# Local attention: the 32 previous tokens' values and weights spread over two partition groups

## The edit

The 32 previous tokens of heads 0 to 7 go to partitions 64 to 95 of `v_prev` and `band_prev`, those of heads 8 to 15 to partitions 96 to 127. The second set of matmuls takes its rows from the group of its head, and goes through the heads in the order 0, 1, 8, 9, 2, 3, 10, 11, and so on. Each of the two copies becomes two DMAs of half the data (11 DMAs for a tile where there were 9), and the semaphore counts follow.

```diff
+    PREV_ROWS = (slice(64, 96), slice(96, 128))
+    PREV_ORDER = [8 * half + 2 * j + o for j in range(4) for half in range(2) for o in range(2)]
+    BAND_IN = 9 * 16
+
+    def by_half(x, half):
+        return x.rearrange("p (o j) t -> p o j t", o=2)[:, :, 4 * half:4 * half + 4, :]
...
-                        eng.dma_start(v_prev[u][P - WIN:P, :], v_sb[u][P - WIN:P, :]).then_inc(v_carried, 16)
+                        for half in range(2):
+                            eng.dma_start(v_prev[u][PREV_ROWS[half], half * 512:(half + 1) * 512],
+                                          v_sb[u][P - WIN:P, half * 512:(half + 1) * 512]).then_inc(v_carried, 16)
...
-                            to = band[u][32 * w - 32:32 * w, w, :, :] if w else band_prev[u][96:128, :, :]
-                            eng.dma_start(to, prev_t[r, :, :]).then_inc(band_ready, 16)
+                            if w:
+                                eng.dma_start(band[u][32 * w - 32:32 * w, w, :, :], prev_t[r, :, :]).then_inc(band_ready, 16)
+                            else:
+                                for half in range(2):
+                                    eng.dma_start(by_half(band_prev[u][PREV_ROWS[half], :, :], half), by_half(prev_t[r, :, :], half)).then_inc(band_ready, 16)
...
-                        for h in range(HEADS):
+                        for h in PREV_ORDER:
                             r, at = place(h)
-                            mm = eng.matmul(op[r:r + 64, h // 2, 0:WIN], v_prev[p][96:128, h * DH:(h + 1) * DH],
-                                            band_prev[1 - p][96:128, at, :],
-                                            start=False, stop=True, skip_group_check=True, tile_position=(96, r))
+                            rows = PREV_ROWS[h // 8]
+                            mm = eng.matmul(op[r:r + 64, h // 2, 0:WIN], v_prev[p][rows, h * DH:(h + 1) * DH],
+                                            band_prev[1 - p][rows, at, :],
+                                            start=False, stop=True, skip_group_check=True, tile_position=(rows.start, r))
```

More of the change, by code:

```diff
@@ L1235, in _ @@
                     slot(n, n % 2, 2)
-                eng.wait_ge(v_carried, 16 * TILES)
+                eng.wait_ge(v_carried, 32 * TILES)
                 for b in range(BATCH):
@@ L1308, in attended @@
                     def attended():
-                        eng.wait_ge(band_ready, 128 * (n - 2))
+                        eng.wait_ge(band_ready, BAND_IN * (n - 2))
                         eng.wait_ge(v_evac, 2 * (n - 2))
-                        eng.wait_ge(v_carried, 16 * (n - 3))
+                        eng.wait_ge(v_carried, 32 * (n - 3))
                         def place(h):
@@ L1532, in values @@
                             if c == 0 and g:
-                                eng.wait_ge(v_carried, 16 * (n - 2))
+                                eng.wait_ge(v_carried, 32 * (n - 2))
                             eng.wait_ge(v_ready, 2 * (n - 1) + c + 1)
```

## The program it belongs to

```python
def local_attention(q, k, v):              # 16 heads of 64, windows of w = 32 tokens
    bq, bk, bv = (t.reshape(b, h, n // 32, 32, 64) for t in (q, k, v))
    def look(t):                           # each window sees itself and the window before it
        p = jnp.pad(t, ((0, 0), (0, 0), (1, 0), (0, 0), (0, 0)))
        return jnp.concatenate([p[:, :, :nw], p[:, :, 1:]], axis=3)
    bk2, bv2 = look(bk), look(bv)
    sim = jnp.einsum('bhwie,bhwje->bhwij', bq, bk2) * 8.0
    sim = jnp.where(mask, -jnp.finfo(sim.dtype).max, sim)
    attn = jax.nn.softmax(sim, -1)
    out = jnp.einsum('bhwij,bhwje->bhwie', attn, bv2)
    return out.reshape(b, h, n, d)

for i in range(6):
    x = attn_layer(shift_tokens(x), Wqkv[i], q_scale[i], k_scale[i], Wo[i]) + x
    x = ffn_layer(shift_tokens(x), g[i], bln[i], W1[i], b1[i], W2[i], b2[i]) + x
```

## The kernel as it stood

| | |
|---|---|
| median of 3 runs | 5879.48 us (5873.65 to 5885.23) |
| the profiled execution's own time | 5873.94 us |
| its span in the profile | 5872.2 us |
| first and last start of line 1323 | 2255.7 and 5799.2 us |
| TensorE matmul busy | 4768.2 us (81%) |
| VectorE busy | 4184.1 us (71%) |
| ScalarE busy | 2929.4 us (50%) |
| GpSimd busy | 2687.4 us (46%) |
| granted TensorE clock, mean of the span | 0.922 |

### Its profile

The page is one execution under the profiler, slowest core; times in us unless marked ns, Lnnn a source line. Parts: engine busy times, 40 slices in busy tenths (PEclk is TensorE's granted clock), DMA queues, the critical chain, the costliest instruction groups (busy, mean ns, idle before and its releaser), DMA issues. The chain is left out here.

```text
span 5872.2 us, 149075 instructions
## 1 busy us (share of the span) xinstructions
PE 4768.2 (81%) x55030; PEld 3126.4 (53%) x55030; DVE 4184.1 (71%) x5662; ACT 2929.4 (50%) x4796; POOL 2687.4 (46%) x1428
## 2 busy tenths in 40 slices
PE   3754777654888857999999899998999899999995
PEld 2533444431334425666666666666666666666664
DVE  4354111143665658999999889898998898999995
ACT  0001222212554435666666666666666666666663
POOL 0000000011000017777777677776767677777772
PEclk8665889876999978999999999999999999999997
DMA  0000000103111011111211121112111121111111
GB/s 21 0 9 0 28 29 24 32 20 62 22 27 27 12 43 47 36 36 36 62 36 36 36 58 36 35 36 49 49 36 33 41 56 33 34 40 40 37 37 48
DMA packets 154626, 202.75 MB, mean 35 GB/s; under 512 B 42073, under 2 KB 80867, under 8 KB 152815
## 3 DMA queue, kind: packets, MB, share of 16 engines
q1 hardware_dynamic: 154512, 201.17, 14.6%
HBM read 63.67 MB, written 11.53 MB: 13 GB/s over the span
## 5 line engine op out<-in xcount | busy, mean ns | idle before, releaser
L1818 POOL TENSOR_TENSOR d_rnorm<-d_sq_clip,neg_half 128x32 f32<-128x32 f32 x192 | 1048.7, 5462 | 70.9 <-DVE d_sq_clip L1650 70.4
L1808 POOL TENSOR_TENSOR d_qk_swap<-d_qk_raw,d_rot 128x512 f32<-128x512 f32 x768 | 960.7, 1284 | 15.2 <-ACT d_qk_raw L1493 14.1
L1267 PE MATMUL d_pair<-d_wqkv,d_xin 128*128 (+1 forms) x1536 | 756.0, 616 | 91.9 <-DVE d_probs L1671 39.3
L99 POOL TENSOR_TENSOR ln_post_rstd<-ln_post_var,neg_half 128x8 f32<-128x8 f32 x16 | 26.6, 1661 | 1586.4 <-DVE ln_post_var L80 1586.4
L961 DVE TENSOR_REDUCE c_mx<-c_ps 128x1 f32<-128x512 f32 (+3 forms) x768 | 396.9, 554 | 266.7 <-PE c_ps L812 260.5
L1795 POOL TENSOR_TENSOR d_probs<-d_probs,d_prec 128x1024 f32<-128x1024 f32 x192 | 368.9, 1921 | 466.6 <-DVE d_prec L1682 466.6
L1279 PE MATMUL d_pair<-ident,d_qk_part 128*128 128x128 f32 x3072 | 430.4, 279 | 140.7 <-DVE d_qk_part L1661 137.7
L1279 PEld LDWEIGHTS d_pair<-ident,d_qk_part 128*128 128x128 f32 x3072 | 358.4, 143 | 322.2 <-issue 242.8
L1632 DVE TENSOR_TENSOR d_qk_part<-d_qk_raw,d_rot 128x1024 f32<-128x1024 f32 x384 | 471.8, 1229 | 47.2 <-issue 34.3
L939 ACT ACTIVATE c_pt<-c_ps 128x512 f32<-128x512 f32 (+1 forms) x640 | 330.5, 557 | 290.7 <-PE c_ps L827 286.6
L1493 ACT ACTIVATE d_qk_raw<-d_pair 128x512 f32<-128x512 f32 x768 | 424.7, 592 | 96.8 <-PE d_pair L1267 96.5
(11 more groups left out here) (248 smaller groups left out, 9509.0 us busy)
## 6 DMA issues: line engine op xcount, KB each, us to landing
d_band<-d_own_t SPq DMA_DIRECT2D x768, 64.0 KB, 2.0
d_band<-d_prev_t SPq DMA_DIRECT2D x576, 64.0 KB, 2.0
d_v_prev<-d_v SPq DMA_DIRECT2D x192, 128.0 KB, 2.3
b_w<-in_L_ffn_w SPq DMA_DIRECT2D x64, 256.0 KB, 3.4
d_band_prev<-d_prev_t SPq DMA_DIRECT2D x192, 64.0 KB, 2.0
d_wqkv<-in_L_ffn_Wqkv SPq DMA_DIRECT2D x6, 1536.0 KB, 8.9
c_qp<-c_q_scratch SPq DMA_DIRECT2D x96, 64.0 KB
c_kp<-c_k_scratch SPq DMA_DIRECT2D x96, 64.0 KB
```

The lines of the kernel that those rows point to most:

```text
L1267: eng.matmul(bank(QK_AT[u][c]), xin[p][:, :], wqkv[:, bass.ds(par, 1), c * 512:(c + 1) * 512].rearrange("p l n -> p (l n)"), start=True, s ...
L1808: mm = eng.tensor_tensor(qk_swap[:, which, :, out:out + hd], qk_raw[:, which, :, src:src + hd], rot[:, bass.ds(par, 1), which, 1, bass.ds( ...
L1818: eng.tensor_tensor(rnorm[:, :], sq_clip[:, :], neg_half[:, 0:2 * HEADS], ALU.pow).then_inc(rn_ready, 1)
```

## A guess before measuring

The prediction took VectorE's chain to bound a pair of slots, with TensorE nearly full too. Of 96 us saved on TensorE over 192 tiles, most would become waits and 10 us remain: 5869 us, between 5842 and 5886.

## On the chip

The kernel now needs 0.98% less time.

The changed kernel takes 5822.16 us (5821.53 to 5828.70, 4 runs) where the kernel before takes 5881.40 us: a ratio of 0.9902 (95% interval 0.9888 to 0.9916), 59 us less. The profiled execution took 5821.53 us, its span is 5819.6 us (5872.2 before), and the mean granted TensorE clock is 0.923 (0.922 before). The lines of the rows grow by 12 or 13, so the same number can stand for two lines: 1267 is now 1279, 1279 is 1291, 1323 is 1336, 1516 is 1529, 1632 is 1645, 1661 is 1674, 1671 is 1684, 1713 is 1726, 1789 is 1802.

What follows compares the result with a forecast made beforehand.

Steps and rivals of the forecast that it cites:

- The cut of the set: Second part of `attended` on TensorE, local layers: 1.12 us to about 0.6 with two row groups, some 0.5 us a tile.
- The pace given for the old set: Second part of `attended` before the change: 32 records in 1.12 us, 33 ns each; the scores take 11.6 ns a record.
- TensorE would give the time back as waits: TensorE, local layers: saved time, 96 us over 192 tiles if all on the path, mostly lengthens waits of 0.53, 0.37, 0.91 us.
- `attended` is not in that loop: Local layers: VectorE's chain through rotated queries and keys, turns and output projection closes the slot pair's cycle, without the attention matmuls.
- only 10 us would be left of the gain: Stretches without slack, at a lower clock or at the pipeline's edges, were counted as the remaining gain: 10 us.
- earlier copies on ScalarE pull VectorE's chain forward: Strongest way to more gain: ScalarE's copies come earlier and VectorE's chain with them, for 5840 us or less.
- The two added copies cost little: SyncE queue: about 0.6 us per added DMA; if late, VectorE's transposes wait 0.2 us more in 96 pairs, about 5899 us.

## Afterwards

### Why the prediction was wrong

The main cause of the 59 us: the second set of attention matmuls in the odd slot, cut from 1.12 to 0.67 us, stood at the head of a chain of work on ScalarE that sets when VectorE starts its rotary product in the next, even slot. The product started 0.16 us earlier, and by that it also came clear of GpSimd's power, with which it had collided. With the two partition groups in the odd slots alone the kernel kept all of the gain (5828.09 us, ratio 0.9902); with them in the even slots alone it took 5893.03 us, slightly more than before (ratio 1.0016).

- The cut of the set was sized right: 0.6 us were estimated, 0.67 us were measured. The pace given for the old set, 33 ns a record, should be 35 (1.12 us over 32 records); nothing hung on it.
- That TensorE would give the time back as waits was right as far as it went. Its waits for VectorE's normalised queries and keys grew from 128.4 to 152.9 us, those for VectorE's scores minus maximum from 32.5 to 73.8 us. For the even slot, the conclusion held: with that slot's set alone cut to 0.67 us the kernel gained nothing.
- The step that failed is "`attended` is not in that loop", that is, that the attention matmuls lie off the chain that sets the length of a pair of slots (an even and an odd one), so that only 10 us would be left of the gain. It was judged by what TensorE does next. The result of the set goes to ScalarE, which stood idle 2.33 us for it after the odd slot's set, then worked 5.3 us without a gap, up to the copies of the raw queries that VectorE's rotary product needs. That product showed a gap of only 0.08 us, so VectorE seemed to be bound by itself; in fact its sequencer got the semaphore late and spent 0.5 us on register work for addresses. Of the 0.45 us saved, 0.16 us a pair went through, some 12 us in the 61 pairs that had no collision.
- More came from something that the prediction didn't look at. In most pairs of the kernel before, the rotary product and GpSimd's small power started within some 10 ns of each other. When the power got through first, in 0.70 us where it otherwise took 1.78, GpSimd ran ahead, and its 1.9 us product then held up a `tensor_scalar` of VectorE; such a pair took 37.56 us instead of 36.55. The trace before had 22 such pairs away from the edges of layers, which lost 24.8 us with the change: some 3.5 us by the first effect (0.16 us each), some 21 us by the end of the collision. Delaying the power by 0.2 us in the kernel before, by a register address computed ahead of it, brought 5838.09 us against 5867.97 (ratio 0.9943).
- The prediction did name "earlier copies on ScalarE pull VectorE's chain forward" as the strongest way to more gain, with 5840 us or less, and the first of the two effects is that one; it was given too little weight against the waits. The collision, some 21 of the 36.6 us that the traces place, stood in no part of it.
- The two added copies cost little, as forecast: VectorE's transposes waited for copies 3 times, 7.4 us in all, where it had been twice, 4.2 us. An exact zero isn't shown: with all copies split and the set cut in the even slots alone, the kernel was 9.5 us slower than before, which may be the copies or a few more collisions.

The 95 pairs together became 49.8 us shorter. The remaining 13.2 us of that fall on 12 long pairs, near the edges and in the middle of layers and among the first tiles, where stretches at a granted clock of 0.5 (1.2 GHz), waits and the same collision mix (6 powers of 0.70 us before, 3 after); that part was not taken apart.

The Trainium skill's page "SBUF — State Buffer", section "Who interferes with whom", states that a VectorE instruction with two SBUF inputs contends with a GpSimd instruction that reads SBUF, that a `tensor_scalar` in a two-port mode contends with GpSimd, and that "Issue order, not op shape, decides who blocks." The trace agrees where the later of the two had to wait: the power that lost to the product ended 0.55 us after it (1.78 us), and the `tensor_scalar` behind GpSimd's product ended 0.16 us after it. It doesn't where the power came first: that one took 0.70 us, but the product behind it became only 0.03 us longer (1.26 against 1.23 us).

### What to carry to other kernels

Before a cut on one engine is called slack, follow every reader of its result, not only that engine's next instruction; a reader that stands idle and then works without a gap may be on somebody's path. In the even slot ScalarE stood idle 2.44 us for the same set, but it waited for TensorE once more (0.80 us) before it had copied the raw queries, and there the cut was worth nothing.

### What the runs showed of the hardware

- TensorE overlaps matmuls of 32 partitions on different partition groups. With one group, two records (within 7 ns) start every 58 ns; with two groups in alternation, four do (within 20 ns), and the set falls from 1.12 to 0.67 us. With eight heads on one group and then eight on the other it took 0.92 us: from 0.27 us on, weight loads and matmuls start in two interleaved rows. The Trainium skill's page "TensorE: Matmul & The Clock Gate", section "The mechanism" of its part on packing small matmuls, states that a weight load for another row group is pulled ahead of matmuls in flight; the interleaved starts and the 0.92 us agree with that.
- When VectorE's product and GpSimd's power start together, the loss is not symmetric. GpSimd's power, 6 to 10 ns ahead and 0.70 us long, lengthened VectorE's product by only 0.03 us (1.26 against 1.23); VectorE's product, when it won, lengthened the power by 1.08 us (1.78 against 0.70).
- Within a batch the kernel before spread by 12, 19 and 22 us, and the kernel with the set cut in the even slots alone, in which product and power also start together, by 20 us; the changed kernel spread by 7 us, and the other kernels in which the two start apart by 6.5 to 16 us. That fits a number of collisions that differs between executions, but only one trace of the kernel before was read, so it is not shown.
